# Unrolled unit heads and retrieval, a re-divided layernorm, and identity products on TensorE between scores and retrieved values

### What does this kernel compute?

```python
def _layernorm(x, axis=-1, eps=1e-05):
    m = jnp.mean(x, axis=axis, keepdims=True)
    v = jnp.var(x, axis=axis, keepdims=True)
    return (x - m) / jnp.sqrt(v + eps)
...
        q = _l2norm(x @ shared_q_w)
        k = _l2norm(x @ shared_k_w)
        v = x @ v_w
...
        scores = jnp.einsum('bhqd,bhkd->bhqk', q, k)
...
        scores = scores * decay_w[None].astype(scores.dtype)
        retrieved = jnp.einsum('bhqk,bhkd->bhqd', scores, v)
        retrieved = retrieved.transpose(0, 2, 1, 3).reshape(B, T, C)
        return retrieved @ o_w.T * out_scale
```

### What was edited?

Layernorm, for all eight calls: VectorE takes the centred copies of two of four pairs from ScalarE, the centred products have three banks instead of two, the variances one instead of two, and ScalarE takes a root of a constant at the start. Unit heads and retrieval are written out instead of looping, and read queries, keys, values and the normed input in place, with no copies by GpSimd. ScalarE now copies queries and keys, and the division by the length lags two units. In retrieval the copy, output product and addition are made for two sequences at once, into a bank of their own. Between the scores of the next sequence and the retrieval of this one, `fill` multiplies the identity by itself four times, 128 columns each, into a bank that nobody reads.

```diff
@@ layernorm @@
-        cent_ps = [ps(f"cent{s}", [P, 512]) for s in range(2)]
-        var_ps = [ps(f"var{s}", [P, 512]) for s in range(2)]
+        first = sb("first", [P, 1])
+        cent_ps = [ps(f"cent{s}", [P, 512]) for s in range(BANKS)]
+        var_ps = ps("var", [P, 512])
...
+                    for k in range(0, PAIRS, 2):
+                        n = PAIRS * u + k
+                        act.wait_ge(mean_made, pair0 + n + 1)
+                        if u >= 2:
+                            act.wait_ge(var_made, unit0 + u - 1)
+                        act.activation(sq[u % 2][:, k], cent_ps[n % BANKS][:, 0:N], ACT.Square).then_inc(sq_act, 1)
+                        act.activation(cent[u][:, k], cent_ps[n % BANKS][:, 0:N], ACT.Copy).then_inc(cent_act, 1)
...
+                act.activation(first[:], core.eps[:], ACT.Sqrt)
                 for u in range(UNITS):
                     centre(u)
...
+                def centre(u):
+                    for k in range(1, PAIRS, 2):
+                        n = PAIRS * u + k
+                        ve.wait_ge(mean_made, pair0 + n + 1)
+                        ve.tensor_copy(cent[u][:, k], cent_ps[n % BANKS][:, 0:N]).then_inc(cent_ve, 1)
...
+                centre(0)
+                if UNITS > 1:
+                    centre(1)
                 for u in range(UNITS):
                     reciprocal(u)
-                    ve.wait_ge(cent_made, pair0 + PAIRS * (u + 1))
+                    if u + 2 < UNITS:
+                        centre(u + 2)
                     scale(u)
@@ unit_heads @@
-                        pool.tensor_copy(xs[s][:, :, 0:SEQ], padded[:, ds(2 * n, 2), 0:SEQ]).then_inc(x_made, 1)
...
-                def body(u, before):
-                    if u is not None:
-                        project(u)
-                    if before is not None:
-                        spread(before)
-                    if u is not None:
-                        lengths(u)
...
+                for u in range(UNITS + 2):
+                    for s in range(2):
+                        if is_unit(u):
+                            project(2 * u + s)
+                        if is_unit(u - 2):
+                            spread(2 * (u - 2) + s)
+                    if is_unit(u - 1):
+                        lengths(u - 1)
@@ decay_retrieval @@
-                with pool.Fori(0, PAIRS) as i:
-                    for s in S2:
-                        b = pool.snap(SLOTS * i + s)
-                        pool.wait_ge(s_made, pool.snap(2 * b + 2))
-                        pool.tensor_copy(qkx[s][:, :, 0:SEQ], qk_all[:, :, ds(b * SEQ, SEQ)]).then_inc(qk_fixed, 1)
-                        pool.wait_ge(got_made, freed(b))
-                        pool.tensor_copy(vx[s][:].rearrange("p f e -> p (f e)"), v_all[:, ds(b * 2 * P, 2 * P)]).then_inc(v_fixed, 1)
...
-                    if i is not None:
-                        score(i, 0)
-                    if before is not None:
-                        product(before, 0)
-                        retrieve(before, 1)
-                    if i is not None:
-                        score(i, 1)
-                    if before is not None:
-                        product(before, 1)
-                    if i is not None:
-                        retrieve(i, 0)
...
+                def product(j):
+                    pe.wait_ge(got_sb, j + 1)
+                    if j:
+                        pe.wait_ge(h_made, j)
+                    pe.matmul(y_ps[:, 0:N], o_w[:], got[j % 2][:], start=True, stop=True).then_inc(y_made, 1)
+
+                def fill():
+                    for n in range(4):
+                        pe.matmul(idle_ps[:, n * P:(n + 1) * P], core.w["ident"][:], core.w["ident"][:], start=True, stop=True)
+
+                score(0)
+                for b in range(BATCH):
+                    if b + 1 < BATCH:
+                        score(b + 1)
+                    fill()
+                    retrieve(b)
+                    if b and b % 2 == 0:
+                        product(b // 2 - 1)
+                product(PAIRS - 1)
...
+                for b in range(BATCH):
+                    weigh(b)
+                    if b >= 3 and b % 2:
+                        add(b // 2 - 1)
+                add(PAIRS - 1)
@@ build @@
-        layernorm(nc, core, "a2_ln", padded_out)
+        layernorm(nc, core, "a2_ln", padded_out, gaps=padded[:, :, SEQ:])
```

More of the change, by code:

```diff
@@ L289, in layernorm @@
     N = 2 * SEQ
-    PAIRS = 4
+    PAIRS, BANKS = 4, 3
     UNITS = len(units)
@@ L318, in means @@
                         n = PAIRS * u + k
[L319 to L323, removed]
+                        if n >= BANKS:
+                            pe.wait_ge((cent_act, cent_ve)[(n - BANKS) % 2], half0 + (n - BANKS) // 2 + 1)
+                        pe.matmul(cent_ps[n % BANKS][:, 0:N], core.centre[:], of_pair(pair(u, k)),
                                   start=True, stop=True).then_inc(mean_made, 1)
                 def variances(u):
[L327 to L330, removed]
+                    pe.wait_ge(sq_act, half0 + 2 * (u + 1))
+                    pe.wait_ge(sq_pool, half0 + 2 * (u + 1))
+                    if u:
+                        pe.wait_ge(std_made, unit0 + u)
                     for k in range(PAIRS):
-                        mm = pe.matmul(var_ps[u % 2][k * ROWS:(k + 1) * ROWS, 0:N], core.mean_mat[:, 0:ROWS], sq[u % 2][:, k],
+                        mm = pe.matmul(var_ps[k * ROWS:(k + 1) * ROWS, 0:N], core.mean_mat[:, 0:ROWS], sq[u % 2][:, k],
                                        start=True, stop=True)
@@ L366, in centre @@
                 def centre(u):
[L367 to L373, removed]
+                    for k in range(0, PAIRS, 2):
[5 more added lines that the diff above has]
+                        act.activation(cent[u][:, k], cent_ps[n % BANKS][:, 0:N], ACT.Copy).then_inc(cent_act, 1)
                 def root(u):
                     act.wait_ge(var_made, unit0 + u + 1)
-                    act.activation(std[u][:], var_ps[u % 2][:, 0:N], ACT.Sqrt, bias=core.eps[:, 0:1]).then_inc(std_made, 1)
+                    act.activation(std[u][:], var_ps[:, 0:N], ACT.Sqrt, bias=core.eps[:, 0:1]).then_inc(std_made, 1)
+                act.activation(first[:], core.eps[:], ACT.Sqrt)
                 for u in range(UNITS):
@@ L1512, in unit_heads @@
     UNITS = BATCH // 4
-    S2 = range(SLOTS)
+    HEADS = 4
     with ExitStack() as ctx:
@@ L1519, in unit_heads @@
         ones = sb("ones", [P, 32])
[L1520 to L1523, removed]
+        sq = [sb(f"sq{s}", [P, 2, N]) for s in range(4)]
+        inv = [sb(f"inv{u}", [P, N]) for u in range(2)]
+        raw_ps = [[ps(f"raw{s}{m}", [P, 512]) for m in range(2)] for s in range(2)]
         n_ps = ps("n", [P, 512])
@@ L1526, in unit_heads @@
         inv_ps = [ps(f"inv{m}", [P, 512]) for m in range(2)]
-        x_made, raw_made, q_sb, k_sb, sq_made, v_made, v_sb, spread_made, unit_made = (
-            sem(n) for n in ("x_made", "raw_made", "q_sb", "k_sb", "sq_made", "v_made", "v_sb", "spread_made", "unit_made"))
+        raw_made, qk_sb, sq_made, v_made, v_sb, spread_made, unit_made = (
+            sem(n) for n in ("raw_made", "qk_sb", "sq_made", "v_made", "v_sb", "spread_made", "unit_made"))
         n_made, root_made, floored, inv_made = (sem(n) for n in ("n_made", "root_made", "floored", "inv_made"))
[L1532 to L1540, removed]
+        w_made, w_sb, ones_made, decay_made = (sem(n) for n in ("w_made", "w_sb", "ones_made", "decay_made"))
+        is_unit = lambda u: 0 <= u < UNITS
+        of_pair = lambda m, n: qk_all[:, m, n * N:(n + 1) * N]
         with nc.Block() as block:
@@ L1544, in _ @@
             def _(pool):
-                for s in S2:
[L1546 to L1551, removed]
-                        pool.tensor_copy(xs[s][:, :, 0:SEQ], padded[:, ds(2 * n, 2), 0:SEQ]).then_inc(x_made, 1)
[L1553 to L1561, removed]
+                for n in range(2 * UNITS):
+                    pool.wait_ge(qk_sb, 2 * (n + 1))
+                    if n >= 4:
+                        pool.wait_ge(n_made, (n - 4) // 2 + 1)
+                    for m in range(2):
+                        op = pool.tensor_tensor(sq[n % 4][:, m], of_pair(m, n), of_pair(m, n), ALU.mult)
+                    op.then_inc(sq_made, 1)
@@ L1563, in _ @@
             @block.tensor
             def _(pe):
[L1565 to L1585, removed]
+                def project(n):
+                    s = n % 2
+                    if n >= 2:
+                        pe.wait_ge(qk_sb, 2 * (n - 1))
+                    for m, w in enumerate(("a2_wq", "a2_wk")):
+                        mm = pe.matmul(raw_ps[s][m][:, 0:N].rearrange("p (b n) -> p b n", n=SEQ), W[w][:],
+                                       padded[:, 2 * n:2 * n + 2, 0:SEQ], start=True, stop=True)
+                    mm.then_inc(raw_made, 1)
+                    if n:
```

(177 more changed lines are left out.)

41 lines of the change are left out of this document (15 added, 26 removed).

### What did one profiled run look like?

How to read it: one execution, slowest core, us unless ns; L and a number is a source line. 1 busy time by engine, 2 the same in 40 slices (tenths; PEclk the granted TensorE clock), 3 DMA queues, 4 the chain that set the end, 5 groups by cost and what they waited for, 6 DMA issues and landing times. The chain is left out here.

```text
span 2197.2 us, 43130 instructions
## 1 busy us (share of the span) xinstructions
PE 1623.9 (74%) x14668; PEld 1115.7 (51%) x14668; DVE 1596.0 (73%) x4082; ACT 1365.0 (62%) x3365; POOL 663.1 (30%) x1014
## 2 busy tenths in 40 slices
PE   3799997997645555655557698766666799999975
PEld 1488873444512222222224465655555478888853
DVE  5556658997589888988846554799999456666644
ACT  1258773452169999999971202399999466666640
POOL 2135544443130000000013222166666233333322
PEclk8799998997679999999998656899999799999995
DMA  5000020000000000000000000000000000000001
GB/s 151 7 9 14 14 80 32 29 20 1 1 6 1 1 1 1 1 1 1 1 1 0 0 0 0 5 10 10 10 10 9 1 1 1 1 1 2 1 1 42
DMA packets 28995, 26.44 MB, mean 12 GB/s; under 512 B 11170, under 2 KB 23120, under 8 KB 28672
## 3 DMA queue, kind: packets, MB, share of 16 engines
q1 hardware_dynamic: 27360, 22.26, 3.4%
q0 software_dynamic: 864, 1.43, 0.3%
q10 hardware_dynamic: 576, 0.26, 0.0%
HBM read 16.96 MB, written 2.34 MB: 9 GB/s over the span
## 5 line engine op out<-in xcount | busy, mean ns | idle before, releaser
L1397 PE MATMUL f_sum_ps<-f_value,f_cols 128*32 128x282 f32 x4096 | 271.6, 406 | 231.6 <-ACT f_value L1413 214.2
L1397 PEld LDWEIGHTS f_sum_ps<-f_value,f_cols 128*32 128x32 f32 x4096 | 121.9, 110 | 381.4 <-ACT f_value L1413 265.9
L1413 ACT ACTIVATE f_value<-f_sin_at 128x4512 f32<-128x4512 int16 x64 | 252.7, 3948 | 8.5 <-DVE f_sin_at L1452 8.5
L1413 ACT ACTIVATE f_value<-f_cos_at 128x4512 f32<-128x4512 int16 x64 | 252.6, 3947 | 0.0
L1444 DVE TENSOR_SCALAR f_angle<-normed,f_scale,f_shift 128x2256 int16<-128x2256 f32 x128 | 180.1, 1449 | 0.0
L781 PE MATMUL f_s_ps<-f_k_all,f_qbd 128*128 128x141 f32 x576 | 95.8, 304 | 92.0 <-ACT f_prob L858 88.3
L1885 POOL TENSOR_TENSOR a_prob<-a_prob,a_rinv 128x384 f32<-128x384 f32 x96 | 79.6, 829 | 245.0 <-DVE a_rinv L2054 245.0
L1360 POOL TENSOR_TENSOR h<-h,normed 128x1128 f32<-128x1128 f32 x2 | 5.1, 2574 | 490.4 <-ACT normed L1417 490.4
L2007 ACT ACTIVATE a_prob<-a_s_ps,a_negmax 128x141 f32<-128x141 f32 x288 | 105.5, 376 | 75.9 <-DVE a_negmax L2042 75.1
L781 PEld LDWEIGHTS f_s_ps<-f_k_all,f_qbd 128*128 128x128 f32 x576 | 76.9, 194 | 114.2 <-ACT f_prob L858 70.7
L1452 DVE TENSOR_SCALAR f_sin_at<-f_angle 128x4512 int16<-128x4512 int16 x64 | 85.4, 1335 | 43.0 <-ACT f_value L1413 42.7
(11 more groups left out here) (360 smaller groups left out, 4522.8 us busy)
## 6 DMA issues: line engine op xcount, KB each, us to landing
m_w<-in_m_w SPq DMA_DIRECT2D x16, 256.0 KB, 2.8
m_share<-expert_share SPq DMA_DIRECT2D x8, 512.0 KB, 8.9
f_qbd<-f_q_all SPq DMA_DIRECT2D x256, 8.8 KB, 1.8
a_qbd<-a_q_all SPq DMA_DIRECT2D x128, 17.6 KB, 1.9
out_h<-h SPq DMA_DIRECT2D x4, 564.0 KB, 4.9
tok_x<-in_x SPq DMA_DIRECT2D x4, 512.0 KB, 13.2
h<-in_txt POOLq DMA_DIRECT2D x1, 1232.0 KB, 12.4
w_f_we<-in_f_we SPq DMA_DIRECT2D x1, 1024.0 KB
```

What stands on the lines that cost most here:

```text
L1397: mm = pe.matmul(sum_ps[j % 2][q][32 * p:32 * (p + 1), 0:N], cols[:, j, r, cs], value[a % 3][:, i, t0:t0 + N], start=(r == 0 and cs == 1), ...
L1413: act.activation(value[a % 3][:], at[k % 2][:], ACT.Sin, bias=-math.pi, scale=STEP).then_inc(value_made, 1)
```

### How fast was the old version?

| | before |
|---|---|
| median of 3 runs | 2199.98 us (2199.41 to 2201.23) |
| profiled execution, its own time | 2198.91 us |
| span of the trace | 2197.2 us |
| TensorE busy | 1623.9 us (74%) |
| VectorE busy | 1596.0 us (73%) |
| ScalarE busy | 1365.0 us (62%) |
| GpSimd busy | 663.1 us (30%) |
| mean granted clock of TensorE | 0.90 |
| layernorm ahead of the block, unit heads, retrieval | 1140 to 1167, 1167 to 1249.6, 1249.6 to 1352 us of the span |

### What did the forecast say?

The prediction took TensorE to set the pace in retrieval, before and after. From 2200 us it took 17 (retrieval), 11 (unit heads), 12 (layernorm) and 2 (next layernorm at full clock): 2158 us, range 2138 to 2184.

### Faster or slower?

Faster: a run takes 1.5% less time than it did.

| | before | after |
|---|---|---|
| median | 2200.61 us (2199.41 to 2201.89) | 2168.39 us (2160.83 to 2172.51) |
| ratio after / before | | 0.985, 95% interval 0.9821 to 0.9878 |
| profiled execution, span | 2197.2 us | 2165.4 us |
| mean granted clock of TensorE | 0.90 | 0.924 |

What follows compares the result with a forecast made beforehand.

Steps and rivals of the forecast that it cites:

- That the clock would rise: Retrieval: inserted products using the whole array lift TensorE from 1.2 GHz to 2.4 GHz, saving 17 us.
- the clock staying low: Retrieval: clock stays at 0.50, inserted products cost about 2.1 us a batch, some 65 us, kernel about 2237 us; slower 0.15.
- Retrieval, forecast -17 us: Retrieval: a batch goes from 3.04 us to near 2.5 us, saving 0.54 us times 32.
- the four terms: Retrieval, per batch at the raised clock: score 0.6, inserted products 1.0, retrieval 0.6, output product 0.25 us.
- Unit heads, forecast -11 us: Unit heads: TensorE no longer waits for VectorE's reciprocal; about 6.1 us a unit for 7.9, 14 less, 3 given back.
- 3 us of longer drain: Unit heads: 3 us of the 14 us gain given back in the longer drain.
- Layernorm, forecast -12 to -14 us: Eight layernorms: 1.28 us table load leaves the path, first means wait less; some 1.6 us each, plus 1 to 2 once.
- the forecast's 1 to 2: Layernorm after retrieval: 1 to 2 us saved because it begins at the full clock.

### Why was the prediction right, and where its terms were off?

**The main cause.** The 32 us have three sources: the layernorm, called eight times, 17.8 us in the traces (with it alone the kernel took 2184.25 us for some 2200 before, ratio 0.9918); the unit heads, 8.3 us (alone: ratio 0.9975, and 7.4 us less in their stage); and the retrieval, 10.0 us, which is the identity products' doing: with them the granted clock there is 1.00 after the first 8 us, and 0.50 throughout without. With all of the change but those products the kernel took 2179.31 us instead of 2168.39, and retrieval 102.7 us instead of 92.0. The largest share is the layernorm's, not the identity products'. These three make 36.1 us; some 4 us more stand in the trace after in stages that the change leaves alone.

**How the total came out.** The forecast was 42 us less and 32 were measured. Retrieval and unit heads brought 10 us less than their terms, the layernorm 4 to 6 more; that these go against each other is luck, and part of why 2168.39 us lies only 10 above the forecast of 2158.

**That the clock would rise: right, and for the reason given.** The prediction argued that in retrieval TensorE was busy all the time and still had 1.2 GHz, while another stage with half of its time idle had 2.4 GHz with products over all 128 rows, so that whole-array products should lift it. The clock was 1.00 for all but the first 8 us. With the identity cut to 32 of its 128 rows, same columns and same number of instructions, it stayed at 0.50 and the kernel took 2225.92 us. The products of that other stage, in the page of the kernel before, use all rows and a quarter of the columns of the array, so it is the rows that the evidence speaks for:

```profile
L1397 PE MATMUL f_sum_ps<-f_value,f_cols 128*32 128x282 f32 x4096 | 271.6, 406 | 231.6 <-ACT f_value L1413 214.2
```

A whole-array product was in retrieval before as well, the output product with 0.77 of 3.04 us a sequence, and the clock was 0.50; how much of such work it takes was not tried. For the clock staying low the prediction gave 2237 us; its own terms (2200, 65 more, 11 and 12 less) make 2242.

The Trainium skill, page "TensorE: Matmul & The Clock Gate", section "Part 1: The HAM clock gate", calls the gate's ratio binary, 1.2 or 2.4 GHz; in all eight traces the granted clock is 0.50 or 1.00, and what a stretch has between them is a mean of both. The same section says that the level is set by how busy the array has been recently; here TensorE counted as busy 138.56 of 140 us mostly with products on 32 and 71 rows and stayed at 1.2 GHz, so "busy" in the profile's sense does not decide it, and the measurement goes before.

**Retrieval, forecast -17 us, measured -10: the step that was mis-sized.** The forecast took 2.5 us a sequence and multiplied by all 32. Measured were 2.70 us in steady state (0.66 scores, 1.09 identity products, 0.62 retrieval, 0.33 output product), which makes 32 x 0.34 = 11 us, not 17. Each of the four terms was too low, by 0.02 to 0.09 us, and the saving is the small difference of two large numbers. The output product was read too small: the forecast took about 0.5 us for it before the change, where from its start to that of the retrieval behind it there are 0.77. The second part left out was the start. Until the clock rises the identity products cost 2.08 us at 1.2 GHz and give nothing: the fourth group of scores begins 9.6 us after the first, where before it was 8.1.

**That the loop and the copies cost nothing in retrieval was in the forecast only by silence, and it holds.** With the new retrieval but no identity products, in the kernel before, the stage took 102.7 us against 101.9. The identity products put into the old loop reached 2.64 us a sequence, no worse than 2.70 in the written-out one. What the filling hides there is a wait: without it every second group of scores waits for VectorE's weights (1.73 us for 1.24).

**Unit heads, forecast -11 us, measured -8.3: the direction right, the reason not.** The forecast said that with the spreading two units behind TensorE would no longer wait for VectorE's reciprocal. The traces show the opposite. In the steady units before, TensorE did not wait for the reciprocal; it waited 0.74 us for VectorE's copy of the values in most units and 1.02 us for VectorE's division ahead of the second spread. Both waits are gone, as each spread now stands between projections, and a wait of 0.80 us for the reciprocal is new. The reciprocal did bear on it before too, by way of VectorE's order: it took 1.92 us there, ahead of the copy that TensorE waited for. With the new unit heads alone the waits are those of the kernel after.

The sizes: at 2.4 GHz a unit went from 7.86 us (third root to fourth) to 6.87, not to 6.1. The forecast's 7.9 was such a unit; over six units the mean was 8.26, at a mean clock of 0.91, and after it is 1.00. From the first root to the eighth the stage took 58.07 us and takes 48.25, 9.8 less. Given back were 1.5 us, ahead of the first root; behind the last root nothing changed (12.1 and 12.2 us), where the forecast had 3 us of longer drain.

**Layernorm, forecast -12 to -14 us, measured -17.8.** The forecast had 1.28 us of table load and 0.3 us besides in each call, and once 1 to 2 us where a layernorm begins at the full clock. Measured are 2.2 us in the mean of eight calls, from 1.4 to 3.2. In the layernorm of this block the first reciprocal came 2.1 us sooner after the first product, and part of that was given back at the end of the stage, where a spread took 1.32 us at the lower clock for 0.76 at the higher. Where the stage begins at 2.4 GHz, as behind the filled retrieval, more stays: that call went from 27.6 to 24.4 us, against 25.7 with the new layernorm alone behind an unfilled retrieval; these 1.3 us are the forecast's 1 to 2. The Trainium skill, page "ScalarE activation tables: per-element evaluation and per-set limits", section "What a function is on this engine", puts two functions of different sets one load of 1283 ns apart; the trace agrees, 1.28 us.

**What was not forecast: 4 us more in the other stages.** The stage of wide attention, same code in both, took 370.5 us from layernorm to layernorm before and 374.4 after. Its first 49 us, before and then after:

```profile
1751.00:1800.00 49.00, 43.13 (x301) 36.64 (x302) 21.41 (x63) 27.73 (x102) 12.61 (x29) 0.92 0.01 1
```

```profile
1717.00:1766.00 49.00, 43.02 (x282) 36.73 (x283) 20.00 (x59) 26.32 (x96) 12.23 (x29) 0.84 0.00 1
```

The clock rose later (mean 0.84 for 0.92) and 282 matmuls were begun instead of 301. This is not the identity products' doing: the stage took 373.1 to 374.4 us in the traces of all seven kernels other than the one before, also where only the layernorm (374.4), only the unit heads (373.1) or only the retrieval without those products (374.0) was new. It is the trace of the kernel before that stands alone. Why the clock comes up later in one kernel than in another there was not tried, and with one trace of each it is not known whether other executions of the kernel before have the 370.5 us. A few microseconds of this kind may lie in every gain above that is taken from the time of a whole kernel.

### What carries over to other kernels?

Read the granted clock beside the busy time: a stage that is TensorE's, 97% busy at 0.50, may be shortened by adding whole-array work, if that costs less than the clock gives back; here 1.09 us of added products a sequence turned 3.04 us into 2.70, and on a quarter of the rows the same addition made the kernel 57 us longer than that. Price the start of such a stage apart from its steady rate. Price a helper that is called eight times in every call: the early table load and the re-divided work of the layernorm, not tried apart, brought more here than the filling did. Before a wait is said to go away, look which wait it is: TensorE's idle time in the unit heads was not put down to the reciprocal in any steady unit. And before a difference between two traces in unchanged code is put down to the change, look at the traces of the other kernels: here the odd one was the kernel before.

### What did the hardware show that was not expected?

- TensorE stayed at 1.2 GHz for a stage of 102 us in which it was busy 97 to 99% of the time (mostly tiles of 32 x 71 and 71 x 32, and one whole-array output product a sequence), and through 140 us at 99% with products on 32 rows by 128 columns added. Whole 128 x 128 products in the same places brought 2.4 GHz some 4 us after the first of them in one kernel, and some 7 us in another.
- Times of one kernel spread by some 8 to 12 us from execution to execution in several of these kernels, with the mean clock going along: with identity products 2160.8 us (0.927) to 2172.5 us (0.920), without any, with the new retrieval alone, 2199.6 us (0.903) to 2207.5 us (0.895). Others were tight: 2177.6 to 2179.6 us for the whole change without the identity products. What sets this apart was not tried.
